# New orders and banks around a halved convolution, and query and key stacks transposed by DMA, in a decoder layer

## Chip, core and metric

The kernel runs on one core of a Trainium2 chip. Its engines are TensorE (PE: matmuls and transposes, its weight loads shown as PEld), VectorE (DVE), ScalarE (ACT), GpSimd (POOL), and SyncE (SP), which issues transfers. The metric is the device time of one execution in microseconds (us), the median of the runs shown; less is better.

## What is computed

One decoder layer on eight sequences of 128 tokens by 256 features: causal attention with 16 query and 4 key heads of 16, a long convolution gated by a context, and a feed-forward layer with quantised activations. Cut to what matters:

```python
x = x + attention(layernorm(x), Wq, Wk, Wv, Wo)     # rotary q and k, ALiBi, causal softmax
x = x + hyena(layernorm(x), k, skip, ctx, ctx, 8)
x = x + ffn(layernorm(x), w1, w2, w3)

def hyena(v, k, bias, x1, x2, num_heads):
    kv = vr[:, :, :, None, :] * x2r[:, :, None, :, :]          # 16 groups of 8 x 8 channels
    y = irfft(rfft(kv, n=2 * L) * rfft(k, n=2 * L))[..., :L]   # causal convolution
    y = y + kv * skip
    return einsum('bhijl,bhil->bhjl', y, x1r)
def ffn(x, w1, w2, w3):
    h = silu(bitlinear(x, w1)) * bitlinear(x, w2)              # 256 -> 1024
    return bitlinear(h, w3)        # signs of w times mean |w|, x rounded in groups of 64
```

## The kernel before

Each engine has its own program, written out by hand; semaphores are the only thing that orders them against each other. An engine that waits holds up everything behind it in its program. Three stages follow each other.

**Attention.** Loops over steps `s` with `at_step(stage, b)` run a software pipeline over the sequences: in step `s` the stages of several sequences `b` are issued, each for another `b`. The path of one sequence is: normalise (`norm1`), transpose (`t_x`), project (`qkv`), copy out (`e_qkv`), rotate (POOL `terms`, DVE `rope`), then split each value into three bf16 parts: ACT `hi_parts`, DVE `rests`, ACT `mids`, DVE `lows`. The parts of a head, with six columns for ALiBi, make a stack of 102 columns in `qk[b % 2]`. TensorE transposes the 16 query stacks in two groups of eight into the bank `pq` (`t_q`), and the four key stacks into `pt` (`t_k`); VectorE (`e_q`) and ScalarE (`e_k`) copy them to `qT` and `kT`. Then come `scores`, the row maxima (`maxima`), their transpose (`t_m`, `e_m`), the scores transposed with the maxima subtracted (`scores_t`), the exponentials (`exps`), `values`, its copy `e_pv`, the transpose `t_p` (which waits for that copy), `normalise`, `t_a`, `project` and the residual with the second normalisation.

**Convolution.** It is done in 2 x 16 rounds, four sequences (half of the batch) and 8 x 8 channel pairs a round: POOL multiplies (`products`), TensorE multiplies by a Toeplitz filter from `toep` into one of four `ring` banks (`conv`), VectorE gates and sums (`gate_and_sum`). POOL also makes the skip shares. `t_o(b)` transposes a finished sequence back, two sequences to a bank (`pproj`, then `pq`), `residual3(pair)` adds it on VectorE, and `moments3` leads to the scales of the third normalisation.

**Feed-forward.** ACT normalises (`norm3`), VectorE finds scales and quantises two sequences at a time (`scales_x`, `dequant_x`), TensorE transposes (`t_xq`), ACT rounds to a high part (`e_xq`), TensorE subtracts it (`less_xhi`), ACT copies the low part (`low_x`). `up(b, 0)` is the gate half of 1024 columns, `up(b, 1)` the other; before, they write `ring` banks 0, 1 and 2, 3. ACT applies `silu`, VectorE multiplies (`hidden`) and makes scales (`scales_h`), POOL scales (`scale_h`, writing `hv`), ACT rounds (`round_h`), VectorE dequantises (`dequant_h`), TensorE transposes (`t_h`), ACT and TensorE split it again (`e_h`, `less_hhi`, `low_h`), and `down` multiplies back. `norm3` of sequences 4 to 7 needs nb3 from POOL's `moments3(1)`, which needs the residuals of the second half.

The functions that the change touches, with the lines of the profile:

Of the kernel before, what the change touches and what calls it, by code (L numbers as in the profile page):

```python
# [80 lines left out]
def decoder_layer(nc, x, ctx_t, skip, filt, wqkv, wo, w1t, w2t, w3t, table, out):  # L81
    with ExitStack() as stack:
# [111 lines left out]
        pq = stack.enter_context(nc.psum_tensor("pq", [P, 2 * 512], BF16))  # L194
        pt = stack.enter_context(nc.psum_tensor("pt", [P, 512], F32))
        pproj = stack.enter_context(nc.psum_tensor("pproj", [P, 512], F32))
        pacc = stack.enter_context(nc.psum_tensor("pacc", [P, 512], F32))
        pt_bf = pt[:, :].bitcast(BF16)

# [8 lines left out]
        def pair_bank(pair):  # L208
            return (pproj[:, :], pq[:, :].bitcast(F32))[pair % 2]

        def hidden_banks(b):
            return (ring[:, 0, :], ring[:, 1, :]) if b == B - 1 else (pq[:, :].bitcast(F32), pproj[:, :])
# [9 lines left out]
        def _(sp):  # L222
# [26 lines left out]
        def _(pe):  # L249
# [31 lines left out]
            def t_q(b, r):  # L281
# [7 lines left out]
                for i in range(8):  # L289
                    last = tr(pq[0:STK, i * P:(i + 1) * P], qk[u][:, 8 * r + i, :], ident_bf[:, :])  # L290
                last.then_inc(sem("qT_ps"), 1)

            def t_k(b):
                u = b % 2
                pt_free(pe)
                for g in range(NKV):
                    last = tr(pt_bf[0:STK, g * P:(g + 1) * P], qk[u][:, NH + g, :], ident_bf[:, :])
# [3 lines left out]
            def scores(b, r):  # L301
                u = b % 2
                pe.wait_ge(sem(f"qT_ready{r}"), b + 1)
                pe.wait_ge(sem("kT_ready"), b + 1)
# [123 lines left out]
            for s in range(1, B + 2):  # L428
# [11 lines left out]
                at_step(t_q, s + 1, 0)  # L440
                at_step(t_k, s + 1)
# [5 lines left out]
                at_step(t_q, s + 1, 1)  # L447
# [11 lines left out]
            def t_o(b):  # L459
                pe.wait_ge(sem("oT_ready"), (b // HB + 1) * G)  # L460
                pe.wait_ge(sem("skip_ready"), (b // HB + 1) * G)
                if b < HB:
                    pe.wait_ge(sem("at_ready"), B)
                    pe.wait_ge(sem("qT_ready1"), B)
                else:
                    pe.wait_ge(sem("x3_ready"), (b - HB) // 2 + 1)
# [33 lines left out]
            def up(b, m):  # L500
                u = b % 2
                pe.wait_ge(sem("xlo_ready"), b + 1)
                if b == 0:
                    pe.wait_ge(sem("signs_ready"), 3)
                    pe.wait_ge(sem("z_ready"), ROUNDS)
# [3 lines left out]
                for f in range(2):  # L509
                    n = 0  # L510
                    for part in (xhi, xlo):
                        for k in range(CK):
                            last = mm(ring[:, 2 * m + f, :], part[:, u, k, :], w[:, k, f * 512:(f + 1) * 512],  # L513
# [849 lines left out]
```

## Time and profile before

| | |
|---|---|
| median of 3 runs | 236.08 us (235.94 to 236.9) |
| profiled execution | 237.1 us, of which its span 235.0 |
| busy TensorE, VectorE, ScalarE, POOL | 85%, 75%, 46%, 44% of the span |
| mean granted clock of TensorE | 0.949 of full |
| chain that ended last | DVE 33%, PE 28%, issue 19%, POOL 14% |

The span is the time from the first to the last instruction; the rest of the execution lies around it. Times inside the trace count from the start of the span. The attention takes up the stretch to about 105 us, the convolution that to about 160, the feed-forward layer the rest; they overlap at their borders. The chain of waits follows the last instruction back to what released it. Its shares tell which engine ended last, and "issue" is time in which the engine waited for nothing that the profile shows. TensorE's busy time is modelled for overlapping matmuls, so two matmuls can be busy at once; where one starts after another, the starts of the weight loads tell more.

### The profile page before, as it was taken

To read this page: it belongs to the slowest core of one execution; us is meant where nothing else is said; L and a number is where in the kernel's file an instruction comes from. 1 tells how busy PE (TensorE), PEld (TensorE's weight loads), DVE (VectorE), ACT (ScalarE), POOL (GpSimd) and SP (SyncE) were. 2 spreads that over 40 slices of the span, in tenths; PEclk is the share of its full clock that TensorE was granted. 3 is DMA by queue.
4 is the path that set the end of the run, shared out by engine and by line. 5 is a ranking of instruction groups with operands and counts; after the bars stand their busy time and mean duration, and the time that the engine had idled before them with its cause. 6 is when DMAs were issued, how large, how long until landed. Compare 5 with 4: busy or idle time off the path is not lost.

```text
span 235.0 us, 3867 instructions
## 1 busy us (share of the span) xinstructions
PE 200.7 (85%) x1326; PEld 135.0 (57%) x1326; DVE 176.4 (75%) x349; ACT 108.7 (46%) x210; POOL 102.6 (44%) x174
## 2 busy tenths in 40 slices
PE   7648988999997979789999799668875599999974
PEld 2235636586764747458778588532533366756652
DVE  1847884888879577567999999976763599975690
ACT  2255647675755724340792001231140957657633
POOL 3440533234273130658999889700216043133420
PEclk9976999999999999999999999965999599999999
DMA  6898000000000000002323133100000001000001
GB/s 223 292 416 263 4 0 0 4 0 3 1 3 0 0 4 0 3 0 72 108 71 110 45 89 93 43 4 0 0 0 0 3 0 45 3 22 22 22 3 67
DMA packets 9810, 11.98 MB, mean 51 GB/s; under 512 B 832, under 2 KB 8640, under 8 KB 9792
## 3 DMA queue, kind: packets, MB, share of 16 engines
q1 hardware_dynamic: 9648, 11.21, 14.3%
q10 hardware_dynamic: 144, 0.53, 0.6%
q8 instruction: 11, 0.18, 0.3%
q14 instruction: 7, 0.06, 0.1%
HBM read 10.69 MB, written 1.05 MB: 50 GB/s over the span
## 4 chain that ended last, share of the span: by engine, by line
DVE 33%; PE 28%; issue 19%; POOL 14%; ACT 3%; DMA 1%; POOLq 0%; DVEq 0%; ACTq 0%
PE ring L513 9%; DVE oT L927 8%; DVE z L925 7%; DVE nmax L868 3%; POOL rot_b L1168 3%; DVE kv L1078 3%; POOL kv L1199 2%; PE pq L290 2%; DVE ham L1039 2%; PE pacc L555 2%; POOL rot_a L1162 2%; POOL hv L1272 2%; PE pacc L548 1%; DMA xs<-x 1%; POOL skc L1177 1%
## 5 line engine op out<-in xcount | busy, mean ns | idle before, releaser
L1272 POOL TENSOR_TENSOR hv<-pT,hrc 128x1024 f32<-128x1024 f32 x7 | 13.3, 1902 | 50.0 <-DVE htop L1059 50.0
L1199 POOL TENSOR_TENSOR kv<-vT,cT 128x512 f32<-128x512 f32 x32 | 34.0, 1066 | 2.2 <-PE ring L395 2.2
L1052 DVE SCALAR_TENSOR_TENSOR pT<-ring,sw,pT 128x1024 f32<-128x1024 f32 x8 | 10.3, 1282 | 17.6 <-PE ring L513 10.4
L925 DVE TENSOR_TENSOR z<-ring,cT 128x512 f32<-128x512 f32 x32 | 21.8, 680 | 1.6 <-PE ring L395 1.6
L927 DVE TENSOR_REDUCE oT<-z 128x64 f32<-128x512 f32 x32 | 22.0, 686 | 1.1
L653 ACT ACTIVATE pT<-ring 128x1024 f32<-128x1024 f32 x16 | 16.4, 1025 | 13.3 <-PE ring L336 13.3
L868 DVE TENSOR_REDUCE nmax<-ring 128x8 f32<-128x1024 f32 x16 | 19.0, 1219 | 3.5 <-PE ring L314 3.5
L1162 POOL TENSOR_TENSOR rot_a<-raw,tab 128x320 f32<-128x320 f32 x7 | 6.7, 961 | 33.7 <-ACT raw L602 33.7
L393 PE MATMUL ring<-kv,toep 128*128 128x256 f32 x64 | 20.1, 397 | 0.7 <-POOL kv L1199 0.5
L395 PE MATMUL ring<-kv,toep 128*128 128x256 f32 x64 | 19.5, 387 | 0.0
L394 PE MATMUL ring<-kv,toep 128*128 128x256 f32 x64 | 19.5, 387 | 0.0
L765 ACT ACTIVATE w1f<-xs,nb,rs 128x256 f32<-128x256 f32 x8 | 4.3, 593 | 28.8 <-POOL nb L1256 28.8
L734 ACT ACTIVATE pT<-ring,sw 128x1024 f32<-128x1024 f32 x8 | 8.9, 1111 | 17.9 <-PE ring L513 17.9
L860 DVE COPY qT<-pq 102x1024 bf16<-102x1024 bf16 x16 | 11.0, 688 | 7.7 <-PE pq L290 7.6
L1182 POOL TENSOR_TENSOR skc<-skc,vT 128x256 f32<-128x256 f32 x8 | 5.8, 727 | 20.3 <-ACT vT L671 19.7
L336 PEld LDWEIGHTS ring<-nmT,sel_bf 128*128 128x128 bf16 x128 | 9.9, 97 | 7.6
L312 PE MATMUL ring<-mask_bf,ident_bf 128*128 128x512 bf16 x32 | 13.2, 413 | 0.5 <-DVE qT L860 0.5
L395 PEld LDWEIGHTS ring<-kv,toep 128*128 128x128 f32 x64 | 12.5, 195 | 1.8
L394 PEld LDWEIGHTS ring<-kv,toep 128*128 128x128 f32 x64 | 12.5, 195 | 1.8
L290 PE MATMUL pq<-ident_bf,qk 128*102 128x128 bf16 x128 | 10.7, 231 | 3.3 <-DVE qk L852 2.9
L314 PEld LDWEIGHTS ring<-kT,qT 102*128 102x128 bf16 x128 | 10.7, 104 | 4.6 <-issue 1.1
L393 PEld LDWEIGHTS ring<-kv,toep 128*128 128x128 f32 x64 | 10.8, 193 | 4.4 <-issue 3.6
(178 smaller groups left out, 522.6 us busy)
## 6 DMA issues: line engine op xcount, KB each, us to landing
toep<-filt SPq DMA_DIRECT2D x32, 128.0 KB, 2.0
cT<-ctx_t SPq DMA_DIRECT2D x2, 512.0 KB, 8.9
w1f<-w1t SPq DMA_DIRECT2D x1, 1024.0 KB, 11.2
w2f<-w2t SPq DMA_DIRECT2D x1, 1024.0 KB, 12.8
w3f<-w3t SPq DMA_DIRECT2D x1, 1024.0 KB, 14.9
out<-res SPq DMA_DIRECT2D x8, 128.0 KB, 1.7
xs<-x SPq DMA_DIRECT2D x1, 768.0 KB, 6.8
tab<-table ACTq DMA_DIRECT2D x1, 516.0 KB, 3.8
```

Source lines behind the costliest of these rows:

```text
L290: last = tr(pq[0:STK, i * P:(i + 1) * P], qk[u][:, 8 * r + i, :], ident_bf[:, :])
L312: mm(bank, ident_bf[:, :], repeat(mask_bf), start=True, stop=False)
L393: mm(ring[:, slot, C:2 * C], toep[:, t % U, P:C], kvs[:, 0, :], start=True, stop=False)
L394: mm(ring[:, slot, C:2 * C], toep[:, t % U, 0:P], kvs[:, 1, :], start=False, stop=True)
L395: mm(ring[:, slot, 0:C], toep[:, t % U, 0:P], kvs[:, 0, :], start=True, stop=True)\
L513: last = mm(ring[:, 2 * m + f, :], part[:, u, k, :], w[:, k, f * 512:(f + 1) * 512], start=(n == 0), stop=(n == 2 * CK - 1))
L653: nc.scalar.activation(pT[:, u, 8 * r:8 * r + 8, :].rearrange("p h t -> p (h t)"), src, ACT.Exp)\
L868: V.tensor_reduce(nmax[:, u, 8 * r:8 * r + 8], ring[:, 2 * r:2 * r + 2, :].rearrange("p g (i k) -> p (g i) k", i=GRP), AX.X, ALU.max, nega ...
L925: tt(zt, y, ci, ALU.mult).then_inc(sem("z_ready"), 1)
L927: V.tensor_reduce(oT[:, t // G, :, chans], zt, AX.X, ALU.add).then_inc(sem("oT_ready"), 1)
L1199: Q.tensor_tensor(kv[:, t % NSLOT, :, :, :], vi, cj, ALU.mult).then_inc(sem("kv_ready"), 1)
L1272: Q.tensor_tensor(split(hv[:, u, :], NF), split(hid[:, u, :], NF), over(hrc[:, u, :], QG), ALU.mult)\
```

## The change

It has three parts.

1. **Stacks by DMA.** For sequences 2 to 7 the transposes `t_q`, `t_k` and their copies `e_q`, `e_k` go. SP issues one transposing DMA per sequence from the whole stack, padded with zeros to 128 columns a head, into `qkT`, which takes the place of `qT` and `kT`. `scores` waits for it, and `hi_parts` of the sequence two later waits for it too. `mids(s+1)` and `lows(s+1)` become `mids(s+2)` and `lows(s+2)`, at later places of the step; `rests` and `norm1` change places.
2. **Banks.** `pq` and `pproj` become the two halves of one tensor `duo` (`pq_pproj` in the trace). The first gate product (`up(0, 0)`) writes these two; all others write `ring` banks 2, 3, and the up half writes 0, 1. The last block's `t_h` uses banks 2, 3.
3. **Orders.** In the convolution `t_o`, `scale_means`, `scales_x(0)`, `dequant_x(0)` and POOL's `moments3(0)` stand at other rounds; `t_xq(0)` and `less_xhi(0)` follow the last convolution; `scales_x(1)` and `dequant_x(1)` follow `scales_h(0)`; `norm3(4)` and `norm3(5)` stand at the end of ScalarE's step 2.

```diff
-        qk = [sb(f"qk{i}", [P, NH + NKV, STK], BF16) for i in range(2)]
+        qk = [sb(f"qk{i}", [P, NH + NKV, P], BF16) for i in range(2)]
-        qT = sb("qT", [P, 2, NH, P], BF16)
-        kT = sb("kT", [P, 2, NKV, P], BF16)
+        qkT = sb("qkT", [P, 2, NH + NKV, P], BF16)
+        qT, kT = qkT[:, :, 0:NH, :], qkT[:, :, NH:, :]
...
+        def gate_banks(b):
+            return duo if b == 0 else ring[:, 2:4, :]
...
@@ in sync, behind the first four filter loads
+            for b in range(2, B):
+                sp.wait_ge(sem("k_hi_ready"), 2 * (b + 1))
+                sp.wait_ge(sem("k_mid_ready"), b + 1)
+                sp.wait_ge(sem("low_ready"), 2 * (b + 1))
+                sp.wait_ge(sem("scoresT_ps"), 2 * (b - 1))
+                sp.dma_start(qkT[:, b % 2, :, :], qk[b % 2][:, :, :].rearrange("p h c -> p (h c)"), transpose=True)\
+                    .then_inc(sem(f"qkT_in{b % 2}"), 16)
...
@@ in scores
+                if b < 2:
+                    pe.wait_ge(sem(f"qT_ready{r}"), b + 1)
+                    pe.wait_ge(sem("kT_ready"), b + 1)
+                else:
+                    pe.wait_ge(sem(f"qkT_in{u}"), 16 * (b // 2))
...
@@ in t_o
-                    pe.wait_ge(sem("x3_ready"), (b - HB) // 2 + 1)
+                    pe.wait_ge(sem("gate_ready"), 1)
...
@@ in up
                 if b == 0:
                     pe.wait_ge(sem("signs_ready"), 3)
+                    if m == 0:
+                        pe.wait_ge(sem("x3_ready"), 2)
+                    else:
+                        pe.wait_ge(sem("z_ready"), ROUNDS - 2)
+                elif b == 1 and m == 0:
                     pe.wait_ge(sem("z_ready"), ROUNDS)
...
@@ TensorE's rounds
-                if t == G + 4:
+                if t == G + 7:
                     scale_means()
-                if t in (G + 1, G + 2):
-                    t_o(2 * (t - G - 1))
-                    t_o(2 * (t - G - 1) + 1)
-                if t == ROUNDS - 2:
-                    t_xq(0)
-                    less_xhi(0)
+                if t in (G + 4, G + 5):
+                    t_o(2 * (t - G - 4))
+                    t_o(2 * (t - G - 4) + 1)
+            t_xq(0)
+            less_xhi(0)
...
@@ in hi_parts
+                if b >= 4:
+                    act.wait_ge(sem(f"qkT_in{u}"), 16 * (b // 2 - 1))
...
@@ ScalarE's steps, attention and feed-forward
-                at_step(mids, s + 1)
                 at_step(hi_parts, s + 2)
...
                 at_step(e_qkv, s + 3)
+                at_step(mids, s + 2)
                 at_step(e_pv, s - 1)
...
-                if s in (1, 3):
-                    norm3(s + 3)
-                    norm3(s + 4)
+                if s in (2, 3):
+                    norm3(2 * s)
+                    norm3(2 * s + 1)
...
@@ VectorE, constants; POOL's moments3(0) at round G + 10, before G + 12
+                V.memset(qk[u][:, :, STK:], 0.0).then_inc(sem("aug_ready"), 1)
...
@@ VectorE's rounds
-                if t == G + 6:
+                if t == G + 7:
                     scale_factors()
-                if t == G + 11:
+                if t == G + 9:
                     scales_x(0)
-                if t == G + 12:
+                if t == G + 10:
                     dequant_x(0)
-            scales_x(1)
-            dequant_x(1)
```

How the instructions stand on an engine, at three places. TensorE, one attention step, from the second half's scores to the transposed second half: L290 and L297 are `t_q` and `t_k`, L356 is `t_p` (L369 in the change), L336 (L349) the end of one bank of `scores_t`. Before:

```order
L336 MATMUL ring<-nmT,sel_bf 128x128 x4
L290 MATMUL pq<-ident_bf,qk 102x128 x8
L297 MATMUL pt<-ident_bf,qk 102x128 x4
L356 MATMUL pproj<-tab,pv 128x128 x4
L333 MATMUL ring<-ident_bf,mask_bf 128x512
```

And now:

```order
L349 MATMUL ring<-nmT,sel_bf 128x128 x4
L369 MATMUL pq_pproj<-tab,pv 128x128 x4
L346 MATMUL ring<-ident_bf,mask_bf 128x512
L347 MATMUL ring<-qkT 128x512
L349 MATMUL ring<-nmT,sel_bf 128x128 x4
```

The two groups of transposes are gone, and `t_p` follows the first half of `scores_t` at once; the other group of eight, in front of `t_x`, is gone in the same way.

ScalarE in the same step, from `e_m` (`nmT`) to the exponentials; L627 to L631 are `mids` (L642 to L646 in the change), L660 is `e_pv` (there L675), L638 is `e_k`. Before:

```order
L645 COPY nmT<-pt 128x128
L602 COPY raw<-pproj 128x384
L660 COPY pv<-pacc 128x512
L653 ACTIVATE pT<-ring 128x1024
L638 COPY kT<-pt 102x512
L653 ACTIVATE pT<-ring 128x1024
L667 COPY atT<-pacc 128x256
L594 COPY xnT<-pproj 128x256
L627 CAST qk<-rest 128x16x32
L630 CAST qk<-rest 128x4x16
L631 CAST qk<-rest 128x4x16
```

And now:

```order
L660 COPY nmT<-pt 128x128
L615 COPY raw<-pq_pproj 128x384
L642 CAST qk<-rest 128x16x32
L645 CAST qk<-rest 128x4x16
L646 CAST qk<-rest 128x4x16
L675 COPY pv<-pacc 128x512
L668 ACTIVATE pT<-ring 128x1024 x2
L682 COPY atT<-pacc 128x256
```

`mids` has moved from behind the step's exponentials to in front of `e_pv`, for a sequence one further.

TensorE at the end of the convolution: L393 to L395 are one round (L406 to L408 in the change), L488 and L495 `t_xq(0)` and `less_xhi(0)`, L513 the hidden products. Before:

```order
L393 MATMUL ring<-kv,toep 128x256
L394 MATMUL ring<-kv,toep 128x256
L395 MATMUL ring<-kv,toep 128x256
L488 MATMUL pt<-tab,w2f 128x128 x2
L495 MATMUL pt<-xhi,neg_ident_bf 128x256
L393 MATMUL ring<-kv,toep 128x256
L394 MATMUL ring<-kv,toep 128x256
L395 MATMUL ring<-kv,toep 128x256
L513 MATMUL ring<-w1s,xhi 128x512 x2
```

And now:

```order
L406 MATMUL ring<-kv,toep 128x256
L407 MATMUL ring<-kv,toep 128x256
L408 MATMUL ring<-kv,toep 128x256
L497 MATMUL pt<-tab,w2f 128x128 x2
L504 MATMUL pt<-xhi,neg_ident_bf 128x256
L527 MATMUL pq_pproj<-w1s,xhi 128x512 x2
```

The transpose of the first x stands behind the last round, and the first gate product writes the two spare banks.

## Rows read from the trace of the kernel before

**Rows 1.** Windows view, one attention step: length, busy by engine, clock, DMA share, GB/s.

```profile
39.80:49.75 9.95, 9.85 (x93) 6.64 (x91) 8.73 (x18) 6.26 (x15) 3.37 (x5) 1.00 0.01 2
```

**Rows 2.** Timeline of TensorE's weight loads in that step: start, length, line.

```profile
40.64 0.10 PEld L312 LDWEIGHTS ring<-mask_bf,ident_bf 128*128 128x128 bf16 x1
...
47.32 0.52 PEld L290 LDWEIGHTS pq<-ident_bf,qk 128*102 128x102 bf16 x8
...
47.76 0.29 PEld L297 LDWEIGHTS pt<-ident_bf,qk 128*102 128x102 bf16 x4
...
47.99 0.42 PEld L356 LDWEIGHTS pproj<-tab,pv 128*128 128x128 f32 x4
```

**Rows 3.** Timeline of VectorE and ScalarE in that step (idle before, releaser bracketed).

```profile
41.49 0.64 ACT L627 CAST qk<-rest 128x512 bf16<-128x512 f32 x1
...
42.30 0.85 ACT L615 CAST qk<-rot 128x768 bf16<-128x768 f32 x1
...
45.73 0.42 DVE L850 TENSOR_TENSOR qk<-rest,qk 128x256 bf16<-128x256 f32 x1
...
46.16 0.58 ACT L660 COPY pv<-pacc 128x512 f32<-128x512 f32 x1 [0.54 <-PE pacc L347]
```

**Rows 4.** Source view of line 843: ns minimum, median, maximum.

```profile
L843 DVE TENSOR_TENSOR rest<-rot,qk x8: 484/494/823, 12.6 to 76.4; 128x320 f32<-128x320 f32 x8
```

**Rows 5.** The page, part 6: KB of one transfer, us to landing.

```profile
out<-res SPq DMA_DIRECT2D x8, 128.0 KB, 1.7
xs<-x SPq DMA_DIRECT2D x1, 768.0 KB, 6.8
```

**Rows 6.** Timeline, VectorE finishing sequence 2's query and key stack.

```profile
34.83 0.22 DVE L852 TENSOR_TENSOR qk<-rest,qk 128x64 bf16<-128x64 f32 x1
```

**Rows 7.** Windows view, line 925 alone: us, busy VectorE (products), clock, DMA share, GB/s.

```profile
118.50:131.70 13.20, 6.81 (x10) 1.00 0.31 100
```

**Rows 8.** Timeline, end of the convolution and the first hidden layer.

```profile
154.57 0.69 PE L488 MATMUL pt<-tab,w2f 128*128 128x128 f32 x2 [3.63 <-DVE w2f L1034]
...
158.75 0.69 DVE L925 TENSOR_TENSOR z<-ring,cT 128x512 f32<-128x512 f32 x1 [1.60 <-PE ring L395]
...
160.08 0.68 DVE L1015 TENSOR_REDUCE xam<-w1f 128x8 f32<-128x512 f32 x1
...
161.97 0.69 DVE L1034 SCALAR_TENSOR_TENSOR w2f<-xv,xsc_up 128x512 f32<-128x512 int8 x1
...
165.71 1.28 DVE L1052 SCALAR_TENSOR_TENSOR pT<-ring,sw,pT 128x1024 f32<-128x1024 f32 x1 [3.05 <-PE ring L513]
...
167.25 0.38 PE L488 MATMUL pt<-tab,w2f 128*128 128x128 f32 x2
...
168.82 1.90 POOL L1272 TENSOR_TENSOR hv<-pT,hrc 128x1024 f32<-128x1024 f32 x1 [17.70 <-DVE htop L1059]
168.84 0.11 PEld L513 LDWEIGHTS ring<-w1s,xhi 128*128 128x128 f16 x2 [0.65 <-ACT xlo L755]
```

**Rows 9.** Windows view, the hand-over to the feed-forward layer.

```profile
155.00:160.00 5.00, 3.66 (x11) 2.07 (x10) 3.30 (x6) 2.03 (x3) 0.00 (x0) 0.50 0.01 3
```

**Rows 10.** Chain of waits: start, length, engine, line; first and fourth hidden products.

```profile
159.59 6.08 PE ring L513 x16
...
189.03 1.73 PE ring L513 x8
```

**Rows 11.** Windows view, ScalarE from round_h to low_x of feed-forward step 3.

```profile
192.88:195.29 2.41, 2.41 (x5) 1.00 0.16 54
```

**Rows 12.** Timeline, feed-forward steps 1 to 3.

```profile
172.51 1.28 DVE L1052 SCALAR_TENSOR_TENSOR pT<-ring,sw,pT 128x1024 f32<-128x1024 f32 x1 [2.17 <-PE ring L513]
...
175.10 1.21 DVE L1078 SCALAR_TENSOR_TENSOR kv<-hi,hrel 128x1024 f32<-128x1024 int8 x1
...
182.08 1.09 ACT L765 ACTIVATE w1f<-xs,nb,rs 128x256 f32<-128x256 f32 x2 [7.29 <-POOL nb L1256]
...
188.76 0.21 PEld L513 LDWEIGHTS ring<-w1s,xhi 128*128 128x128 f16 x2
```

More of the change, by code:

```diff
@@ L208, in pair_bank @@
         def pair_bank(pair):
-            return (pproj[:, :], pq[:, :].bitcast(F32))[pair % 2]
+            return (pproj[:, :], duo[:, 0, :])[pair % 2]
         def hidden_banks(b):
-            return (ring[:, 0, :], ring[:, 1, :]) if b == B - 1 else (pq[:, :].bitcast(F32), pproj[:, :])
+            return (ring[:, 2, :], ring[:, 3, :]) if b == B - 1 else (duo[:, 0, :], pproj[:, :])
+        def gate_banks(b):
+            return duo if b == 0 else ring[:, 2:4, :]
         def down_bank(b):
@@ L289, in t_q @@
                 for i in range(8):
-                    last = tr(pq[0:STK, i * P:(i + 1) * P], qk[u][:, 8 * r + i, :], ident_bf[:, :])
+                    last = tr(pq[0:STK, i * P:(i + 1) * P], qk[u][:, 8 * r + i, 0:STK], ident_bf[:, :])
                 last.then_inc(sem("qT_ps"), 1)
@@ L296, in t_k @@
                 for g in range(NKV):
-                    last = tr(pt_bf[0:STK, g * P:(g + 1) * P], qk[u][:, NH + g, :], ident_bf[:, :])
+                    last = tr(pt_bf[0:STK, g * P:(g + 1) * P], qk[u][:, NH + g, 0:STK], ident_bf[:, :])
                 last.then_inc(sem("kT_ps"), 1)
@@ L512, in up @@
                         for k in range(CK):
-                            last = mm(ring[:, 2 * m + f, :], part[:, u, k, :], w[:, k, f * 512:(f + 1) * 512],
+                            last = mm((gate_banks(b), ring)[m][:, f, :], part[:, u, k, :], w[:, k, f * 512:(f + 1) * 512],
                                       start=(n == 0), stop=(n == 2 * CK - 1))
@@ L690, in _ @@
             e_qkv(3)
+            mids(2)
             for s in range(1, B + 2):
                 at_step(e_x, s + 3)
-                at_step(mids, s + 1)
                 at_step(hi_parts, s + 2)
@@ L733, in silu @@
                     act.wait_ge(sem("hid_ready"), b - 1)
-                nc.scalar.activation(gate[:, u, :], ring[:, 0:2, :].rearrange("p g t -> p (g t)"), ACT.Silu,
+                nc.scalar.activation(gate[:, u, :], gate_banks(b)[:, 0:2, :].rearrange("p g t -> p (g t)"), ACT.Silu,
                                      scale=sw[:, 0:1]).then_inc(sem("gate_ready"), 1)
@@ L965, in _ @@
             rope(3)
+            lows(2)
             for s in range(1, B + 2):
@@ L969, in _ @@
                 at_step(residual2, s - 2)
-                at_step(lows, s + 1)
+                at_step(rests, s + 2)
                 at_step(norm1, s + 5)
-                at_step(rests, s + 2)
                 at_step(rope, s + 3)
@@ L975, in _ @@
                     norm2(B - 2)
-                at_step(e_q, s + 1, 0)
                 at_step(normalise, s - 1)
+                at_step(lows, s + 2)
                 if s != B:
                     at_step(norm2, s - 2)
-                at_step(e_q, s + 1, 1)
                 at_step(maxima, s + 1, 0)
@@ L1051, in hidden @@
                     wait("hscaled", b - 1)
-                V.scalar_tensor_tensor(hid[:, u, :], ring[:, 2:4, :].rearrange("p g t -> p (g t)"), sw[:, 1:2],
+                V.scalar_tensor_tensor(hid[:, u, :], ring[:, 0:2, :].rearrange("p g t -> p (g t)"), sw[:, 1:2],
                                        gate[:, u, :], ALU.mult, ALU.mult).then_inc(sem("hid_ready"), 1)
```

19 lines of the change are left out of this document (7 added, 12 removed).

## The prediction

> **What bounds the kernel now.** The page gives TensorE 85% of the span and VectorE 75%, an average over three stages with different limits, so I read them in turn: first the chain of waits, which names the engine that ends last in each stretch, then the timeline of each.
>
> In the attention TensorE is full: of 9.95 us a step its matmuls cover 9.85, at clock 1.00 [rows 1]. The transposes of the query and key stacks are part of that row: from start to start 0.44 us for eight heads and 0.23 for the four key groups [rows 2], so 0.44 + 0.23 + 0.44 = 1.11 us a step.
>
> In the convolution the chain runs through VectorE: ten gated products in 13.20 us, one every 1.32, and no gap between them [rows 7]. At its end the reader is to see a knot [rows 8 to 10]: TensorE stands 3.63 us before the first transposed x (held behind sequence pair 0's dequantisation), its clock is 0.50 of full after that (the 1.2 GHz level), convolution 31 stands behind the transpose, VectorE waits 1.60 us for it, and the gate and up product of the first block, which needs all the ring banks, starts only at 159.59 and takes 6.08 us, against 2 x 1.73 = 3.46 for the same sixteen matmuls at full clock.
>
> In the feed-forward layer ScalarE stands 7.29 us before `norm3(4)` at 182.08, waiting for nb3 from POOL; behind it stand silu(2) and both copies of hidden block 0, which TensorE needs [rows 12]. From the fourth gate product (188.76) on TensorE is full again.
>
> **The change, part by part.** All times are of the profiled execution (237.1 us, span 235.0); its time is 1.0 above the median 236.08, and I take the same saving off both.
>
> *Attention, TensorE.* From sequence 2 on 2 x 8 + 4 transposes go, six times; six DMAs stand in their place. Cover lost: the stack copies on VectorE and ScalarE go too, so nothing there replaces them as a bound. The full 1.11 us would give 6 x 1.11 = 6.7. I do not take it, because `mids(s+2)` now stands ahead of `e_pv` on ScalarE. In the step of rows 1 to 3: the first removed group lies ahead of the scores, so all after it moves 0.44 earlier. `rests` now follows the residual directly, where the first `lows` stood (45.73 - 0.44 = 45.29), and takes 0.48 to 0.82 [rows 3, 4], so `mids` starts at 45.8 to 46.15. It occupies ScalarE 0.81 us (41.49 to 42.30); `e_pv` follows at 46.65 to 46.95 and ends 0.58 later, 47.2 to 47.55, where before it had ended at 46.74. TensorE reaches `t_p` at 47.32 - 0.44 = 46.88, and waits 0.35 to 0.65 us for it. Against 47.99 the step gains 0.39 to 0.74, not 1.11. What is late next is ScalarE's `e_pv`; the exponentials behind it start once it is done and are not later than their scores. By steps: in step 1 `rests(3)` stays where it was (waiting for rope), `e_pv` is as late as the old transposes: 0.2. Steps 2 to 4: 0.57 each, the middle. Step 5 has no POOL work beside `rests`: 0.74. Step 6 has no `mids`: 1.11. Step 7 gets the last 0.44. Sum 4.2 us (3.6 to 6.7).
>
> *The DMA.* One carries 128 x 20 x 128 two-byte values, 640 KB. No transposing transfer is in this trace. The nearest plain one, xs of 768 KB beside others, landed after 6.8 us; the smallest, a result of 128 KB, after 1.7 [rows 5]. So 1.7 is the lower end, five of the smallest one behind the other, 8.5, the upper. I take 6.8, by the row nearest in size. Issue: stack 2 is complete at 34.83 + 0.22 = 35.05 [rows 6]; the scores of sequence 2 were issued at 40.64 and now want it at 40.64 - 0.44 = 40.2: a window of 5.1 us, so 1.7 us are lost once (nothing to 3.4 by the bounds). For the later ones `lows` is done just after `normalise`, and the scores stand a whole step away, some 9 us: hidden up to 9. SP's queue holds only the filter loads behind them, which are not needed before the convolution. The two padding memsets lie on VectorE ahead of `norm1(1)`, which waits for POOL's root there: nothing, and about 0.5 us without that cover, by the 0.22 us of the small operation in rows 6.
>
> *Convolution and first hidden layer.* VectorE's order of work up to the last round is the same in sum, but it no longer waits, so its last product starts at 158.75 - 1.60 = 157.15 and its sum ends near 158.5. `t_o` behind convolutions 20 and 21 needs sum 15, long done since convolution 20 itself needs round 16; it takes under 1 us for a pair of sequences while VectorE has two rounds, 2.6 us, to go before its residual. So the move costs nothing, and 1.3 us per round of lead if that cover were gone. POOL's `moments3` two rounds earlier keeps ahead of the x scales, which also move two rounds up. Round 27 starts at 157.15 - 4 x 1.32 = 151.9, with x dequantised just ahead of it; its bank is read by 152.6, so convolution 31, as long as a round, ends at 153.9, and transpose, rounding and low part follow in 1.6 us (167.25 to 168.84 for block 1 [rows 8]). The gate half goes to the two spare banks and starts at 155.5, the other half at 157.2 (it needs round 29, started at 154.5), and `hidden(0)` starts at 159.25 if the clock is full. Before: 165.71. That is 6.45 us.
>
> *Feed-forward steps 0 to 3*, chained with lengths of before: hidden, scales and minimum 3.1 us (165.71 to 168.82), x scales and dequantisation 2.6 (160.08 to 162.66), one residual 1.3 (172.51 + 1.28 to 175.10): `hidden(1)` at 166.3 to 166.4. To `dequant_h(0)` 2.6 (172.51 to 175.10): 169.0. Its 1.2 us and 1.8 more to the reciprocals (the 3.1 less 1.28) put POOL's hv(1) at 171.9 to 173.8, 1.90 us long [rows 8, 12]. ScalarE now holds silu(2) and block 0's copies before that, done by 172.1, then waits 1.7 us for hv(1): this is late next. Rounding, the x copy, two low parts and the x low part, five casts without a gap, fill 2.4 us and some 0.2 at the edges [rows 11], to 176.45; the fourth gate product starts at 176.75, against 188.76. By the same lengths hv(1) ended before at 175.10 + 3.0 + 1.9 = 180.0, and nb3 came 2.1 later; now that is 173.8 + 2.1 = 175.9, ahead of `norm3(4)` in its new place at 176.45. So that wait is gone, not moved. From there on both orders are alike. Saving of this and the paragraph above together: 12.0 us.
>
> Sum: 4.2 - 1.7 + 12.0 = 14.5. Profiled 222.6, median 236.08 - 14.5 = **221.6 us**.
>
> A page speaks against the transposes by DMA. Here the rows show 0.44 us for eight on TensorE and no DMA transpose. The Trainium skill, "VectorE: DVE Perf Modes", section "The three transpose paths", gives 1309 ns for a 128x128 two-byte block by DMA and 390 ns on TensorE; twenty in a row would be, as an estimate from that page, 26.2 us a transfer, and the sum a loss near 90 us. "DMA: Bandwidth & Descriptors", section "Latency and other measured facts", gives 261 GB/s for a transposing transfer, an estimated 2.5 us of data, by which the 1.7 us would go. No run here shows either.
>
> **Rivals.** *Slow transposes.* If a transfer pays for its twenty blocks one after the other, each like the smallest transfer here, it takes 20 x 1.7 = 34 us [rows 5], and the six, in one queue, land at 35.1 + 6 x 34 = 239. Sequence 7's scores, five steps after 40.64, would by the forecast stand near 40.2 + 5 x 9.3 = 86.7: 152 us late, less 16.2 saved elsewhere: near 372 us. The point from which it decides: 35.1 + 6 D = 86.7 + 16.2, D = 11.3 us. Above it the kernel is slower than before. For it: nothing in the trace says that the pieces overlap. Against: plain loads of this size take 6.8. The 1309 ns in "VectorE: DVE Perf Modes" of the Trainium skill are a price of this kind.
>
> *The clock stays low at the hand-over.* Before, an idle stretch of 3.63 us was followed by 0.50 [rows 8, 9]. Now the longest is 1.8 us (convolution 30 waits for round 26, behind the x scales), then half-busy stretches. If the clock falls all the same, the first block's products take up to 6.08 instead of 3.46 [rows 10]: 2.6 us back, 224.2.
>
> *Neither wait.* The transfer lands within 5 us and `mids` is never late: 6.7 + 12.0 = 18.7, 217.4 us.
>
> *The wait for nb3 stays.* At its new place `norm3(4)` has 0.5 us of room only; behind it stands silu(3), and the price is what nb3 is late, under 1 us. It lies within the forecast's range.
>
> **How the numbers follow.** Forecast 0.52; low clock 0.20 (224.2, or 225.9 with a transfer of 8.5 us); neither wait 0.13; slow transposes 0.13 (of it nothing near zero, since each us past 11.3 costs six); an unforeseen wait that eats the whole saving 0.02. The range runs from 217.4 to 228.0: low clock and the slowest bounded transfer together are 236.08 - 16.2 + 3.4 + 2.6 = 225.9, and 2.1 more for transfers up to 10 us, which neither bound excludes since no transposing one is here. It leaves out the slow transposes. Under 0.5% (1.2 us) a measurement of this kernel cannot tell from no change. Faster 0.85, same 0.02, slower 0.13.
>
> **What would show it.** DMA issues: 6.8 us from issue to landing of the transposes, and an idle TensorE of 1.7 us before sequence 2's scores, none later. Timeline: steps of 9.2 to 9.6 us, `e_pv` right behind `mids` and TensorE's idle before `t_p` released by ScalarE. Windows: clock 1.00 at the first gate product; `hidden(0)` 2.1 us after the last gated product starts (157.15 to 159.25), before 7.0; no idle of several us on ScalarE before `norm3(4)`; the fourth gate product 17.5 us after `hidden(0)`, before 23.0. I am wrong if the transfers queue up, if the clock drops, or if TensorE waits for something else than `pv` in a step.

## The result, and the profile after

The changed kernel takes 223.97 us (median of 4 runs, 221.61 to 224.37) against 236.01 us for the kernel before (4 runs, 234.3 to 236.9): a ratio of 0.948, 95% interval 0.939 to 0.956. Run again later beside three other kernels it took 222.24 us (6 runs, 221.74 to 223.38; ratio 0.942, 0.937 to 0.946). The forecast was 221.6, range 217.4 to 228.0. The profiled execution took 223.59 us, its span 221.5, so 13.5 us of span are gone where the forecast had 14.5.

The first reading is the page: busy time by engine, then TensorE's granted clock in 40 slices of the span.

```profile
PE 190.8 (86%) x1206; PEld 126.0 (57%) x1206; DVE 168.5 (76%) x339; ACT 105.9 (48%) x204; POOL 103.4 (47%) x174
...
PEclk9999799999999999999999999978999999999999
```

TensorE has 120 matmuls less, six times twenty. Two short stretches at a low clock are left, one before the attention is in full swing and one at the convolution's end.

Where the time went is read from windows that are cut at the same events in both kernels (length, busy time and count by engine, clock, DMA share, GB/s). The events are the first transpose of sequence 4's x, the last exponentials, the first and last gated product, and the hidden products 0, 1, 2 and 3. Before:

```profile
32.02:100.39 68.37, 62.82 (x571) 41.41 (x571) 51.46 (x107) 39.09 (x91) 25.42 (x39) 1.00 0.01 2
105.91:158.75 52.84, 46.26 (x213) 37.69 (x212) 48.73 (x87) 15.93 (x18) 42.01 (x69) 0.96 0.23 70
158.75:165.71 6.96, 6.12 (x18) 2.39 (x19) 3.77 (x9) 1.11 (x1) 0.00 (x0) 0.58 0.00 0
165.71:172.51 6.80, 5.88 (x37) 3.55 (x35) 4.48 (x10) 1.86 (x3) 2.41 (x4) 1.00 0.00 0
172.51:184.26 11.75, 5.40 (x29) 2.69 (x27) 5.80 (x15) 3.87 (x7) 3.88 (x8) 0.89 0.00 0
184.26:193.40 9.14, 8.71 (x45) 5.36 (x46) 8.05 (x15) 6.03 (x11) 2.86 (x4) 0.77 0.01 2
193.40:235.00 41.60, 37.03 (x250) 24.62 (x248) 29.04 (x50) 25.11 (x45) 11.56 (x19) 1.00 0.08 26
```

After:

```profile
33.07:96.13 63.06, 57.52 (x451) 35.02 (x451) 41.46 (x95) 36.03 (x86) 25.02 (x39) 1.00 0.30 64
101.65:153.24 51.59, 47.11 (x215) 37.79 (x215) 49.07 (x88) 15.11 (x18) 42.37 (x69) 0.97 0.24 72
153.24:156.51 3.27, 3.27 (x17) 1.61 (x16) 1.36 (x3) 1.93 (x2) 0.00 (x0) 1.00 0.00 0
156.51:164.55 8.04, 6.56 (x38) 3.56 (x36) 7.79 (x16) 2.26 (x5) 2.86 (x4) 1.00 0.00 0
164.55:171.24 6.69, 4.76 (x26) 2.65 (x27) 5.78 (x16) 3.47 (x5) 1.21 (x1) 1.00 0.00 1
171.24:179.90 8.66, 7.44 (x47) 4.33 (x46) 7.96 (x14) 6.57 (x11) 5.79 (x12) 1.00 0.01 2
179.90:221.50 41.60, 37.02 (x250) 24.65 (x248) 29.03 (x51) 24.83 (x44) 11.56 (x19) 1.00 0.08 26
```

| stretch | before | after | change | forecast |
|---|---|---|---|---|
| up to sequence 4's first transpose | 32.02 | 33.07 | +1.05 | 0 |
| attention from there | 68.37 | 63.06 | -5.31 | -4.2, and 1.7 lost to the transfer |
| to the first gated product | 5.52 | 5.52 | 0 | 0 |
| convolution | 52.84 | 51.59 | -1.25 | -1.6 |
| last gated product to hidden(0) | 6.96 | 3.27 | -3.69 | -4.9 |
| hidden(0) to hidden(1) | 6.80 | 8.04 | +1.24 | +0.3 |
| hidden(1) to hidden(3) | 20.89 | 15.35 | -5.54 | -5.8 |
| the rest | 41.60 | 41.60 | 0 | 0 |
| sum | 235.0 | 221.5 | -13.5 | -14.5 |

The sum came out 1.0 us short, but four of its stretches are off by more than 0.9, in both directions. The experiments are about these four.

Timeline rows of the changed kernel that answer to [rows 2, 3, 6, 8, 11, 12] (start, length, engine, line; idle before, releaser in brackets):

```profile
41.18 0.38 PE L325 MATMUL ring<-mask_bf,ident_bf 128*128 128x512 bf16 x1
...
48.12 0.65 PE L369 MATMUL pq_pproj<-tab,pv 128*128 128x128 f32 x4 [0.15 <-ACT pv L675]
...
146.87 0.81 PE L406 MATMUL ring<-kv,toep 128*128 128x256 f32 x2 [2.00 <-DVE z L940]
147.47 1.06 PE L407 MATMUL ring<-kv,toep 128*128 128x256 f32 x2
...
156.51 1.28 DVE L1067 SCALAR_TENSOR_TENSOR pT<-ring,sw,pT 128x1024 f32<-128x1024 f32 x1 [1.88 <-PE ring L527]
...
159.62 1.90 POOL L1287 TENSOR_TENSOR hv<-pT,hrc 128x1024 f32<-128x1024 f32 x1 [12.81 <-DVE htop L1074]
...
160.38 1.18 DVE L1033 TENSOR_SCALAR xsc<-xam 128x8 f32<-128x8 f32 x1
...
171.97 1.05 ACT L757 CAST hi<-hv 128x1024 int8<-128x1024 f32 x1 [1.82 <-POOL hv L1287]
...
173.86 0.47 POOL L1271 TENSOR_TENSOR nb<-nmean,rs 128x4 f32<-128x4 f32 x1
174.40 1.11 ACT L780 ACTIVATE w1f<-xs,nb,rs 128x256 f32<-128x256 f32 x2
...
174.76 0.59 PE L527 MATMUL ring<-w1s,xhi 128*128 128x512 bf16 x2
```

And the page's row for the transposing transfers (median us from issue to landing):

```profile
qkT<-qk SPq DMA_TRANSPOSE x6, 4.2
```

The first four are sequence 2's scores (no wait for the transfer), `t_p` behind `e_pv`, convolution 30 after 2.00 us of standing, and its second piece of matmuls at 1.06 in place of 0.59. Then come the first hidden product, VectorE's x scale that takes 1.18 us while POOL's product runs, and ScalarE's 1.82 us before block 1, which the forecast had at 1.7. nb3 ends at 174.33 and `norm3(4)` starts at 174.40, so the 7.29 us of [rows 12] are gone. The fourth gate product starts at 174.76.

### The profile page after: what moved, and what is told of

The parts are those of the page before. It is cut to its first block, busy times and chain, and to the rows that moved or that the text cites. A ratio compares the mean times of both kernels' runs of the same rounds, so it can differ in the third digit from the quotient of the medians.

```text
span 221.5 us, 3595 instructions
## 1 busy us (share of the span) xinstructions
PE 190.8 (86%) x1206; PEld 126.0 (57%) x1206; DVE 168.5 (76%) x339; ACT 105.9 (48%) x204; POOL 103.4 (47%) x174
## 2 busy tenths in 40 slices
DMA packets 25361, 15.89 MB, mean 72 GB/s; under 512 B 16384, under 2 KB 24192, under 8 KB 25344
## 3 DMA queue, kind: packets, MB, share of 16 engines
HBM read 10.69 MB, written 1.05 MB: 53 GB/s over the span
## 4 chain that ended last, share of the span: by engine, by line
DVE 42%; PE 19%; issue 19%; POOL 14%; ACT 3%; DMA 2%; POOLq 0%; DVEq 0%; ACTq 0%
DVE oT L942 7%; DVE z L940 7%; DVE nmax L883 4%; PE ring L527 4%; DVE kv L1093 3%; DVE ham L1054 3%; POOL kv L1214 2%; DVE pT L1067 2%; POOL rot_b L1183 2%; POOL rot_a L1177 2%; DMA xs<-x 2%; POOL hv L1287 2%; DVE xsc L1033 2%; POOL skc L1192 2%; POOL rs L1204 1%
## 5 line engine op out<-in xcount | busy, mean ns | idle before, releaser
L406 PE MATMUL ring<-kv,toep 128*128 128x256 f32 x64 | 20.5, 403 | 3.5 <-DVE z L940 2.9
L407 PE MATMUL ring<-kv,toep 128*128 128x256 f32 x64 | 19.8, 393 | 0.0
L408 PE MATMUL ring<-kv,toep 128*128 128x256 f32 x64 | 19.5, 387 | 0.0
L406 PEld LDWEIGHTS ring<-kv,toep 128*128 128x128 f32 x64 | 10.2, 193 | 8.9 <-issue 8.4
L349 PEld LDWEIGHTS ring<-nmT,sel_bf 128*128 128x128 bf16 x128 | 10.3, 100 | 8.1 <-issue 0.8
L288 PE MATMUL pq_pproj<-wqkv_s,xnT 128*128 128x384 f32 x32 | 12.1, 499 | 2.0 <-ACT xnT L607 2.0
L408 PEld LDWEIGHTS ring<-kv,toep 128*128 128x128 f32 x64 | 12.6, 196 | 1.8
L749 ACT ACTIVATE pT<-ring,sw 128x1024 f32<-128x1024 f32 x7 | 7.8, 1114 | 12.1 <-PE ring L527 12.1
L349 PE MATMUL ring<-nmT,sel_bf 128*128 128x128 bf16 x128 | 12.9, 224 | 0.0
L346 PE MATMUL ring<-ident_bf,mask_bf 128*128 128x512 bf16 x32 | 12.6, 392 | 0.4 <-ACT nmT L660 0.4
L347 PE MATMUL ring<-qkT 102*128 102x512 bf16 x32 | 12.6, 395 | 0.0
## 6 DMA issues: line engine op xcount, KB each, us to landing
w2f<-w2t SPq DMA_DIRECT2D x1, 1024.0 KB, 13.5
w3f<-w3t SPq DMA_DIRECT2D x1, 1024.0 KB, 14.5
```

What stands on the lines that cost most here:

```text
L346: mm(bank, mask_bf[:, :], repeat(ident_bf), start=True, stop=False)
L349: last = mm(bank[:, i * P:(i + 1) * P], sel_bf[:, g * GRP + i, :], nmT[:, u, :], start=False, stop=(i == GRP - 1))
L406: mm(ring[:, slot, C:2 * C], toep[:, t % U, P:C], kvs[:, 0, :], start=True, stop=False)
L407: mm(ring[:, slot, C:2 * C], toep[:, t % U, 0:P], kvs[:, 1, :], start=False, stop=True)
L408: mm(ring[:, slot, 0:C], toep[:, t % U, 0:P], kvs[:, 0, :], start=True, stop=True)\
```

## The experiments

The theory under test: the attention gains its transposes less a wait for `e_pv`; the transfers are hidden; nb3 and the two spare banks give the rest. What is missing from the forecast went to the start, to a low clock at the hand-over to the feed-forward layer, and to VectorE standing beside POOL. The rivals are the forecast's own terms.

**The stacks alone** (kernel before, with part 1 of the change only).

> The kernel before with the stacks part alone: query and key stacks of sequences 2 to 7 transposed by DMA, the new places of rests, mids and lows, the two padding memsets. Banks, convolution order and feed-forward order stay as before. Theory 1 (gain by place, read from the trace of the changed kernel: 5.0 us in the attention steps, 0.8 us lost ahead of them, no wait for a transfer): 236.0 - 4.3 = 231.7 us. Theory 2 (as forecast, 4.2 gained and 1.7 us lost to the first transfer): 233.5 us. Theory 3 (the convolution starts no earlier because something else sets its start): 236 us.

Measured: 233.42 us (4 runs, 232.0 to 235.0) beside 236.22 for the kernel before; ratio 0.988, 0.980 to 0.997. The time itself lies on theory 2, and the runs fall into two pairs, near 232.0 and near 234.9. The trace, which is of one of the slower pair, shows the attention by itself:

```profile
34.12:98.32 64.20, 58.84 (x451) 35.34 (x451) 41.57 (x95) 36.35 (x86) 25.03 (x39) 0.97 0.28 63
34.50:38.22 3.72, 2.61 (x6) 1.12 (x5) 2.20 (x6) 2.35 (x8) 1.77 (x4) 0.70 0.00 0
```

The attention takes 64.20 us, of which 1.03 are one projection at a low clock (four matmuls in 2.59 in place of 1.56 us). Without that it is 63.17, a gain of 5.2 us, close to the 5.31 of the whole change. TensorE waits for no transfer. Another 2.10 us went ahead of it: sequence 4's first transpose comes at 34.12, before at 32.02. So theory 1 holds for the mechanism, while the time, blurred by the start, does not tell it from theory 2.

**The rest alone** (the changed kernel without part 1: all transposes on TensorE).

> The changed kernel without the stacks part: the transposes of query and key stacks stay on TensorE for all sequences, everything from the convolution on is as in the changed kernel. Theory 1 (gain by place, read from the changed kernel's trace: 13.5 - 4.3 = 9.2 us): 226.8 us. Theory 2 (the forecast's 12.0 us, if the missing part was lost only because of the stacks): 224.0 us. If the two parts add up, this gain and that of the stacks alone make 12 to 13.5 us together.

Measured: 227.86 us (4 runs, 226.9 to 228.4), 8.4 below the 236.22 of the kernel before. That is nearer to theory 1 (226.8) than to theory 2 (224.0). In the profiled execution the hand-over went as forecast (the convolution, then the window from the last gated product to hidden(0), at full clock):

```profile
107.42:159.05 51.63, 46.75 (x220) 37.02 (x220) 49.11 (x88) 15.93 (x18) 42.44 (x69) 1.00 0.25 72
159.05:161.26 2.21, 2.21 (x13) 1.13 (x11) 1.37 (x3) 1.11 (x1) 0.00 (x0) 1.00 0.00 0
```

It takes 2.21 us, where the forecast had 2.1 and the changed kernel's profile 3.27. The two parts' savings, 2.8 and 8.4, make 11.2 of the whole change's 12.0 to 13.9; with spreads of 3 us in the first, that is as near as times can tell.

**norm3(4) and norm3(5) alone** (one edit on the kernel before).

```diff
-                if s in (1, 3):
-                    norm3(s + 3)
-                    norm3(s + 4)
+                if s in (2, 3):
+                    norm3(2 * s)
+                    norm3(2 * s + 1)
```

> The kernel before with one edit: norm3(4) and norm3(5) follow step 2's copies in place of step 1's. Theory 1 (the wait for nb3 goes): silu(2) starts near 175.8, hv(1) ends at 179.9, five casts end near 182.4, so the fourth gate product starts near 182.5 in place of 188.9, 6.4 us earlier; VectorE is then the bound and takes back up to 0.9: 229.6 to 230.5 us. Rival (the wait is only moved, behind hv(1) or to norm3(4)'s new place): 235 to 236 us.

Measured: 229.95 us (4 runs, 228.9 to 231.7), ratio 0.974, 0.966 to 0.982, as theory 1 has it; the rival falls. From hidden(0) to hidden(7) it takes 50.04 us (163.07 to 213.11), where the kernel before takes 55.55: 5.5 us. By these windows the two moved lines are some 40% of the whole gain (5.5 of 13.5 us). ScalarE still waits 1.82 us for block 1, as it does in the changed kernel:

```profile
177.31 1.05 ACT L742 CAST hi<-hv 128x1024 int8<-128x1024 f32 x1 [1.82 <-POOL hv L1272]
```

This profile shows one thing more. Its hand-over is that of the kernel before, and TensorE stood there as long (3.62 us), but by the first hidden product the clock was full again:

```profile
158.58:163.07 4.49, 3.65 (x18) 1.83 (x19) 3.77 (x8) 1.11 (x1) 0.00 (x0) 0.97 0.02 4
```

The stretch from the last gated product to hidden(0) took 4.49 us; the profile before has 6.96 at a clock of 0.58, the stacks alone 6.83 at 0.59. By this comparison 2.5 us of the 6.96 were the low clock of that execution, and not the order or the banks.

**The transfer doubled.**

```diff
+                if b > 2:
+                    sp.wait_ge(sem("spare_in"), 16 * (b - 2))
+                sp.dma_start(spare, qk[b % 2][:, :, :].rearrange("p h c -> p (h c)"), transpose=True)\
+                    .then_inc(sem("spare_in"), 16)
                 sp.dma_start(qkT[:, b % 2, :, :], ...
```

The lines left out define the spare memory and hold back its other users.

> The changed kernel with a second transposing transfer of the same stack, into memory that nothing reads, ahead of each of the six. Theory 1 (a window of 5 us at sequence 2, of about 9 at the others): the stack of sequence 2 lands 2.4 to 4.2 us later than it did, TensorE waits 1.6 to 3.4 us for it once and never again: 225.6 to 227.4 us. Rival (the transfers are on the path at each sequence, or slow other work): six times 2.4 to 4.2, 238 to 249 us.

Measured: 224.73 us (4 runs, 223.6 to 225.8). That is below theory 1's 225.6 to 227.4, which started from 224.0, and far from the rival's 238. It is 2.5 above the 222.24 of the changed kernel's later runs. Timelines of SP's queue and of TensorE:

```profile
35.90 2.61 SPq L250 DMA_TRANSPOSE hv<-qk  x1
38.55 2.61 SPq L252 DMA_TRANSPOSE qkT<-qk  x1
...
34.24 2.89 PE L294 MATMUL pq_pproj<-wqkv_s,xnT 128*128 128x384 f32 x4 [1.10 <-ACT xnT L613]
...
42.74 0.39 PE L331 MATMUL ring<-mask_bf,ident_bf 128*128 128x512 bf16 x1 [0.63 <-DMA qkT<-qk]
```

Each transfer holds the queue for about 2.6 us (2.40 to 2.83) and lands 4.1 to 5.8 after its issue, in the median 4.3. With 2.65 us more in front, sequence 2's scores wait 0.63 us, once; none of the later sequences waits. That does not mean that the first window had 2.0 us to spare: in this execution a projection just ahead of the scores ran at a low clock (four matmuls in 2.89 us, 1.56 in the changed kernel's profile) and put them off by 1.33. The room was 2.65 - 0.63 - 1.33 = 0.7 us. The changed kernel's own profile has the same: its transfer is issued at 36.24 and lands at 40.44, and the scores start at 41.18. The forecast's 1.7 us were lost only by its size for the transfer.

**TensorE kept busy before convolution 30**, beside the changed kernel as it is.

```diff
+                if t == ROUNDS - 2:
+                    pe.wait_ge(sem("sw_ready"), 2)
+                    keep_warm(pacc[:, :], 9)
                 conv(t)
```

> The changed kernel as it is, once more, on the chip and in the rounds of the three that follow. By its first four runs: 221.6 to 224.4 us, median 224.0.

> The changed kernel with nine matmuls more on TensorE between convolutions 29 and 30, in the 2.0 us in which it stands; they write a bank that nothing reads. Theory 1 (the low clock at the hand-over comes after that idle stretch, in some executions only): convolutions 30 and 31 run at clock 1.00, the first hidden product starts 2.2 us after the last gated product in place of 3.27, and the median falls by the chance of a low clock times 1.1, to 223.0 to 223.8 us. Rival (the clock falls there whether TensorE stands or not): 3.27 stays, 224.0 us.

Measured: the changed kernel 222.24 us (6 runs); this one 224.25 (6 runs, 221.65 to 224.63). The time went the wrong way, in five of the six runs. In the one that was profiled the edit did what it was for: clock 1.00 from 144 to 152 us and hidden(0) 2.21 us after the last gated product (154.24 to 156.45). The loss lies before: its start was at a low clock, and it reached the first gated product at 102.64, 1.48 us later than the changed kernel that was run beside it (101.16). And that second profile of the changed kernel was at full clock after the same 2.00 us of standing. One profile therefore can't tell this edit from chance, and where the other five runs lost time is not shown; the last kernel below tells more.

**TensorE kept busy at the start** (10, 9, 2 and 4 matmuls where it stood 2.7, 2.2, 0.7 and 1.1 us).

```diff
             qkv(1)
+            keep_warm(pacc[:, :], 10)
             t_q(0, 0)
...
             qkv(2)
+            keep_warm(pacc[:, :], 9)
             t_m(0)
...
```

> The changed kernel with 10, 9, 2 and 4 matmuls more on TensorE in the four stretches before sequence 4's projection in which it stands (2.7, 2.2, 0.7 and 1.1 us); they write a bank that nothing reads. Theory 1 (the half clock between 16 and 40 us, found in each profile so far at another place, follows these idle stretches, and is most of the spread between executions): clock 1.00 up to 40 us, 1.0 to 2.0 us less: 222.0 to 223.0 us, and less spread than 2.8 us. Rival (the spread comes from the loads, or the added matmuls stand in the way): 224 to 226 us.

Measured: 221.77 us (6 runs, 220.35 to 221.93), a spread of 1.6. The clock is 1.00 from 5 to 40 us, against 0.95 in the two profiles of the changed kernel, and sequence 4's first transpose comes at 31.23, against 33.07 and 32.58. The hand-over, left as it was, was low this time (4.38 us for what took 3.29 at full clock):

```profile
5.00:40.00 35.00, 30.46 (x211) 17.08 (x210) 26.28 (x67) 18.22 (x48) 13.70 (x23) 1.00 0.57 189
145.07:149.45 4.38, 4.38 (x12) 3.31 (x13) 4.31 (x7) 0.00 (x0) 0.00 (x0) 0.61 0.00 0
```

So theory 1 holds for the clock of the start. The median moved only 0.5 us; in the profiled execution the hand-over took 1.1 back. Five of its six runs have a mean clock of 0.992; the sixth, at 1.000, is the fastest by 0.8 us.

**POOL's product held back** until VectorE's x scales, for blocks 0 and 2.

```diff
+                if b in (0, 2):
+                    gp.wait_ge(sem("xsc_up_ready"), b // 2 + 2)
```

> The changed kernel with POOL's scaled hidden blocks 0 and 2 held back until VectorE's x scales of pairs 1 and 2 are formed. Theory 1 (VectorE's scale instruction of 0.17 us takes 1.18 because it stands until POOL's 1.90 us product ends): it takes 0.17 at both places; the second hidden product comes 7.0 us after the first in place of 8.04, and 1.0 to 1.6 us reach the end: 222.4 to 223.0 us. Rival (1.18 us is what the instruction takes there, or POOL is then late for ScalarE and takes it back): 224 us or more.

Measured: 224.21 us (6 runs, 222.9 to 226.1), which is the rival's figure: no gain, and a loss in the hidden stretches (8.61 us from hidden(0) to hidden(1), 8.04 without the edit). VectorE, then POOL:

```profile
158.51 0.17 DVE L1033 TENSOR_SCALAR xsc<-xam 128x8 f32<-128x8 f32 x1
...
159.68 2.27 DVE L1049 SCALAR_TENSOR_TENSOR w2f<-xv,xsc_up 128x512 f32<-128x512 int8 x1
...
159.09 2.31 POOL L1289 TENSOR_TENSOR hv<-pT,hrc 128x1024 f32<-128x1024 f32 x1 [13.09 <-DVE xsc_up L1036]
```

The scale instruction takes 0.17 as foreseen. But POOL's product, released early, now meets the two instructions behind it: it takes 2.31 in place of 1.90 us, and the dequantisation 2.27 in place of 0.69, ending 0.55 after the product. The mechanism of theory 1 stands; its price was moved, not taken away. So POOL was held back longer, and for block 0 alone:

```diff
+                if b == 0:
+                    gp.wait_ge(sem("xq_ready"), 2)
```

> The changed kernel with POOL's scaled hidden block 0 alone held back, until VectorE has dequantised x of pair 1 (the run before released it at the scales, and VectorE's dequantisation then took 2.27 in place of 0.69 us). Theory 1 (VectorE stands while POOL's long product runs, whichever of these instructions meets it): scale instruction 0.17, dequantisation 0.69, the second hidden product 7.0 us after the first, 1.0 us less at the end than the changed kernel's 222.2 of the last call. Rival (a further instruction behind them stands instead, or ScalarE waits for the late block): no gain.

Measured: 221.56 us (6 runs, 219.85 to 223.41; ratio 0.940 to the kernel before, which was run beside it; the changed kernel had 0.942). The trace is clearer than the time:

```profile
154.57:161.60 7.03, 6.00 (x36) 3.56 (x35) 6.78 (x15) 1.87 (x4) 1.16 (x1) 1.00 0.00 0
154.57:204.80 50.23, 45.92 (x283) 28.64 (x287) 41.76 (x81) 31.48 (x54) 19.52 (x32) 1.00 0.04 14
```

It takes 7.03 us from hidden(0) to hidden(1) and 50.23 to hidden(7), where the changed kernel takes 8.04 and 51.24. All of the 1.0 us reaches the end.

**e_pv ahead of mids** on ScalarE, as before the change.

```diff
-                at_step(mids, s + 2)
                 at_step(e_pv, s - 1)
+                at_step(mids, s + 2)
```

> The changed kernel with e_pv ahead of mids on ScalarE in each attention step, as it stood in the kernel before. The changed kernel's trace shows TensorE waiting 0.15 to 0.18 us for e_pv in three of the steps and nothing in the others. Theory 1 (that is the whole price of the order): 0.5 us less, the waits for pv gone, the stack 0.6 us later and its transfer still hidden. Rival (the forecast's price, 0.35 to 0.65 us a step in most steps): 2 to 3 us less.

Measured: 222.12 us (4 runs, 220.2 to 224.3), which tells nothing at this spread. The attention, between the same events as above:

```profile
31.76:93.80 62.04, 56.85 (x451) 34.98 (x451) 40.98 (x95) 36.23 (x85) 25.23 (x39) 1.00 0.36 65
```

It takes 62.04 us against 63.06. The order costs 1.0 us, twice theory 1's price and half of the rival's or less. TensorE's idle before `t_p` was only part of it: in the step of 48 us the exponentials stood 2.13 us apart (48.00, 50.13), here 1.76 (46.70, 48.46).

**mids(2) behind e_x(4).**

```diff
-            mids(2)
             for s in range(1, B + 2):
                 at_step(e_x, s + 3)
+                if s == 1:
+                    mids(2)
```

> The changed kernel with mids(2) behind e_x(4) on ScalarE in place of ahead of it. Theory 1 (in the changed kernel sequence 4's projection waits 1.10 us for xnT because mids(2) is ahead of it, 0.46 before): it waits 0.46, and 0.6 us reach the end. Rival (the transfer of stack 2 leaves later and TensorE waits for it at sequence 2's scores): nothing, with a wait for the transfer at 40 to 41 us.

Measured: 222.65 us (4 runs, 221.7 to 224.3). Neither theory is right: TensorE's wait before the projection falls from 1.10 to 0.46 as foreseen, it waits for no transfer, and yet the stretch takes 63.07 us, as long as ever. The wait has moved to ScalarE:

```profile
34.84 0.83 ACT L630 CAST qk<-rot 128x768 bf16<-128x768 f32 x1 [0.96 <-DVE rot L854]
```

`hi_parts(3)` starts 2.59 us after sequence 4's first transpose, in the changed kernel 2.58 (35.65 less 33.07): the rotation of sequence 3 sets it, and what ScalarE does before is hidden.

**All of them together** (without the order of `e_pv`).

> The changed kernel with the edits together: matmuls that fill TensorE's idle stretches before sequence 4's projection and between convolutions 29 and 30, block 0's product on POOL held back, mids(2) behind e_x(4). Theory (start at clock 1.00, hand-over 2.2 us after the last gated product, 1.0 us at the second hidden product, 0.6 at sequence 4): from the 221.8 us of the warm start, 219.4 to 220.6 us, with a spread under 2 us. Rival (the gains do not add, as one late engine takes them back): 221.5 to 222.5 us.

The last fill at the start has two matmuls here, not four. Measured: 219.48 us (6 runs, 219.30 to 219.87), ratio 0.933, 0.929 to 0.936, as the theory has it. The mean clock is 0.999 to 1.000 in all six runs, and they lie within 0.57 us, where the changed kernel spreads over 2.8 and 1.6 us. This tells what one profile could not. With only the start filled, five of six runs lost clock; with the hand-over filled too, none did. The other two edits, each alone, left it between 0.977 and 0.992. It is the fastest kernel run here, 2.8 us below the changed kernel's 222.24.

## Why the prediction was right, point by point

- *Attention, TensorE.* Right mechanism, price too high: 5.31 us gained, not 4.2. The term mis-sized is the wait for `e_pv`. The forecast took 2.5 us off the full 6.7; the run with `e_pv` first puts it at 1.0, and the steps are 9.2 us long as foreseen. The rival *Neither wait* came half true: the transfer landed in time, but `mids` did make `e_pv` late. The remaining 0.4 was not tried by itself; the nearest wait is that for row maxima: in the step of 69 to 78 us TensorE stood 1.50 us for them, behind a normalisation that waits for POOL.
- *The transfer.* Mis-sized: the forecast took 6.8 us from a plain load of near size; it is 4.2, so nothing was lost at sequence 2. What it said of the window (5.1 us; 4.9 in the trace, from 36.24 to 41.18) and of the later ones was right; in the doubled run no later sequence waits. With its own 4.2 the forecast would have been 219.9.
- *Slow transposes.* This rival fell: the six land after 4.1 to 5.7 us, not 34. The Trainium skill, "VectorE: DVE Perf Modes", section "The three transpose paths", by whose 1309 ns a block the estimate was 26.2 us, does not describe twenty blocks in one transfer here. The 261 GB/s of the Trainium skill, "DMA: Bandwidth & Descriptors", section "Latency and other measured facts", gave an estimate of 2.5 us of data. The Trainium skill states that figure there for a non-contiguous middle dimension, and about 350 to 400 GB/s for the contiguous case. The queue was held 2.36 to 2.69 us a transfer: the trace agrees with the lower figure, though the stack here lies without gaps.
- *The start.* A term that was not in the forecast: 1.05 us lost. Of it 0.62 is the first load: x of sequence 0 landed at 4.81 us, before at 4.19; in the other profiles it landed anywhere between 3.99 and 4.67. From its landing to sequence 4's first transpose it took 28.26 us, before 27.83. The two memsets are not the cause; `norm1(1)` came 3.80 us after that landing, 3.98 before. From 24.5 to 28.5 us TensorE ran at a mean of 0.59 of full clock, after 2.24 us of standing, but the kernel before had lost clock in its start too (0.70 and 0.73 in the 12 us from 12 on), elsewhere. With the idle stretches filled the 28.26 become 26.6. Seven other profiles of kernels with the whole change and this start have the transpose at 31.76 to 34.05, so the 1.05 us belong to these two executions rather than to the change.
- *The convolution.* 1.25 of 1.6 us. VectorE no longer waits, as said, but one x scale took 0.54 in place of 0.17 us beside POOL's product.
- *The hand-over.* The forecast's 2.1 us were right at full clock (2.21), and the rival of the low clock happened in the profiled execution: 3.27. Its place was another, convolutions 30 and 31 and not the first hidden products, and its price 1.1 us, not 2.6. Of nine profiles of kernels that keep the 2.0 us of standing there, two were low. That it follows the standing rests on the runs in which all of it is filled. The forecast's saving of 4.9 us was also taken from an execution whose own hand-over was low: from the 4.49 us that the same code took in the run of `norm3` alone, with the first hidden products at full clock, to 2.21 it is 2.3. The forecast counted the clock's return (6.08 against 3.46 us) as the work of the change; no run shows that it is.
- *hidden(0) to hidden(1).* The failed step: "x scales and dequantisation 2.6" took its 0.17 us scale from a place where POOL stood idle [rows 8]. Moved behind `scales_h(0)`, it meets POOL's product and takes 1.18: 1.0 us, shown by taking it back.
- *nb3.* Right in mechanism and size: the wait is gone (5.5 us alone), not moved. The room at its new place was 0.07 us, not 0.5.
- *The fourth gate product* came 18.25 us after hidden(0) (156.51 to 174.76), 17.5 forecast; VectorE's x scale, two items up, is most of the difference: with block 0 held back it came after 17.67. After it 0.6 us were given back (46.74 us to the end, 46.13 before), since VectorE, not TensorE, is the later one at hidden(3); the forecast had the two orders alike from there.

The sum was near because 1.1 and 1.7 us too pessimistic in the attention met 1.05 + 0.35 + 1.2 + 0.9 + 0.3 us too optimistic elsewhere. The side rests on the mechanisms, which held; that the middle was 1.1% off the first median and 0.3% off the second is in part luck.

## What to carry to other kernels

When an instruction is moved, take its duration from a row in which the neighbour engine does what it will do at the new place, not from where it stood alone. A transfer that must be hidden is judged by its window, and doubling it measures the room in that window, once it is checked that the one who waits was not itself late in that execution. Where runs of one kernel fall into groups, look at the clock of the idle stretches first: filling them took the spread from 1.6 to 2.8 us down to 0.6 here, where until then effects of 1 us showed in the traces alone. A time that a forecast takes from one profile should be read at the clock of that profile.

## What was not expected of the hardware

- One DMA transposed a stack of 128 x 2560 two-byte values (640 KB) from SBUF to SBUF in 4.2 us, less than a plain load of 768 KB took beside others (7.1 us in the same profile). The page counts 16384 packets under 512 B, where the kernel before has 832: the six transfers go in small pieces.
- VectorE's scale instruction of 128 x 8 values took 0.17 us alone and 0.54 to 1.18 beside a POOL product; at 160.38 it ended 0.04 us after the product did (161.56 and 161.52). The dequantisation, with two inputs in SBUF, stood in the same way (0.69 to 2.27), and POOL's product stood when it came second (2.31 for 1.90). The hidden product and the residuals, which read one input from PSUM, kept their lengths beside it (1.27 and 0.68, in the run with block 0 held back). The Trainium skill, "SBUF — State Buffer", section "Who interferes with whom", says that a VectorE instruction with two inputs in SBUF, or one in a mode that uses both ports, contends with GpSimd, and that whichever comes first has the shared ports for its whole instruction while the other blocks; one with at most one SBUF input outside these modes does not contend. The four cases agree, if the scale instruction is in such a mode, which the trace does not name.
- After the same 2.0 us of standing in the same place, TensorE's clock was low in two profiles and full in seven. Here the granted clock after the same idle stretch differed from execution to execution, at 1.1 us a time; what decides it is not shown.
